# First stage of a vision block: half of the normalising and the shift on GpSimd

## Chip, core and metric

One core of a Trainium2 chip runs the whole program. The core's engines work from queues of their own and meet only at semaphores: TensorE (PE, matrix products and transposes), VectorE (DVE), ScalarE (ACT), GpSimd (POOL) and SyncE (SP, here only issues transfers). The metric is the time of one execution on the device in microseconds; lower is better.

## What is computed

The input `x` has 256 channels and 96 x 96 = 9216 positions. Every position is normalised over its channels, a frequency filter and a 1x1 convolution give a gate, a second 1x1 convolution gives the values, and a mixture-of-experts layer with eight experts follows. The part that matters here is the first line:

```python
def _ln_c(v, eps=1e-6):
    m = jnp.mean(v, axis=1, keepdims=True)
    s = jnp.var(v, axis=1, keepdims=True)
    return (v - m) / jnp.sqrt(s + eps)

x = x + _L0_conv_ref(_ln_c(x), Wq, bq, Wk, bk, Wv, bv)      # inside: a = abs(x); per channel
t = _to_tokens(x)                                            # minimum and maximum of a over all
t = t + _L0_ffn_ref(_ln_t(t), gate_w, gate_b, w1, b1, w2, b2)  # positions, then the filter
```

The filter needs each channel's minimum and maximum over all positions, so nothing behind the first stage starts before all of the image is normalised.

## The kernel before

The image is cut into 18 chunks (`NCH`) of 512 positions. A chunk is four tiles (`CT`) of 128 positions on the partitions by 256 channels in a row. The first stage does for each chunk k:

1. SyncE loads it, channels on the partitions, into one of two work buffers (`load_x`).
2. TensorE transposes it in eight 128x128 pieces so that positions lie on the partitions (`turn_x`, helper line 1168).
3. ScalarE copies it out of PSUM into `xt`, which is kept for the whole program (`keep_x`, L515).
4. VectorE takes sums of each tile (`x_sums`, L709, four instructions) and turns them into mean and variance `mv` (`x_gather`, L715).
5. ScalarE takes the root of the variance (`x_deviation`, L527), VectorE the reciprocal `rstd` (`x_inverse`, L722) and then `shift` = -mean x rstd (`x_offset`, L727).
6. ScalarE computes rstd x value + shift for each of the four tiles into the third or fourth work buffer (`x_normalised`, L532).
7. TensorE transposes the result back (`turn_f`, helper line 1176), ScalarE copies it into `fc` (`keep_f`, L519).
8. VectorE reduces it to the greatest and smallest magnitude (`greatest`, L750, `smallest`, L754).

The order on each engine is written by hand. `pipeline(engine, n, turn, stages)` runs through slots s = 0, 1, ...; in slot s each listed step works on chunk s - lag, in the order of the list. The first six slots and the last three are written out, the twelve between are a hardware loop of two slots per turn. ScalarE's list is (0, keep_x), (1, x_deviation), (2, keep_f), (1, x_normalised); VectorE's is x_sums of chunk s-1, greatest of s-3, x_gather of s-1, smallest of s-3, x_inverse and x_offset of s-1; TensorE's is turn_x of s and turn_f of s-2. Buffers with two numbers alternate by k mod 2, and the waits for chunk k-2 protect them.

GpSimd makes a few constant tables at the start and is then idle until `x_turned` says that the transposes of chunk 15 are done. Then it issues eight transfers of 1.59 MB each that fill the table of expert slots with blank rows (L449). SyncE's queue loads the table `basis_f` behind the last chunk of `x`, and then the first tables of the wave stage.

Behind the stage come a quantising stage with forward sums (to about 139 us), the wave stage with the query convolution (from 142 us; GpSimd adds two squares there, L456, and VectorE splits the root into `hi` and `lo`, L849 and L851), the values with routing, the experts, and the final sum.

Of the kernel before, what the change touches and what calls it, by code (L numbers as in the profile page):

```python
# [20 lines left out]
F32 = mybir.dt.float32  # L21
# [4 lines left out]
ALU = mybir.AluOpType  # L26
# [3 lines left out]
C, H, W = 256, 96, 96  # L30
HW = H * W
P = 128
KC = C // P
NT = HW // P
CT = 4
# [13 lines left out]
ROWS = 12288  # L49
BLANK = 12  # L50
NOWHERE = 1 << 20
PERIOD = 24576 // P
# [19 lines left out]
def past(k, n):  # L72

    return not isinstance(k, int) or k >= n
# [35 lines left out]
def program(nc, x, wT, b_qv, gate_w, gate_b, w1, w2, b12T, fwd, inv, out):  # L110
    ctx = ExitStack()
    with ctx:
        def sem(name):
            return ctx.enter_context(nc.semaphore(name))

        def sb(name, shape, dt, where=ctx):
            return where.enter_context(nc.sbuf_tensor(name, shape, dt))
# [57 lines left out]
        rstd = [sb(f"rstd{b}", [P, CT], F32, one) for b in range(2)]  # L175
        shift = [sb(f"shift{b}", [P, CT], F32, one) for b in range(2)]
        eps = sb("eps", [P, 2], F32, one)
        std = [sb(f"std{b}", [P, CT], F32, one) for b in range(2)]
# [62 lines left out]
        shift2_done = sem("shift2_done")  # L241
        f_ready = sem("f_ready")
        f_turned = sem("f_turned")
        f_kept = sem("f_kept")
        ranged = sem("ranged")
        range_steps = sem("range_steps")
        magnitudes = sem("magnitudes")
# [171 lines left out]
        def _(pool):  # L419
# [26 lines left out]
            pool.wait_ge(made, MADE)  # L446
            pool.wait_ge(x_turned, NCH - 2)
            for q in range(ROWS // P // BLANK):
                pool.dma_start(slot_rows.rearrange("(p r) c -> p r c", p=P)[:, q * BLANK:(q + 1) * BLANK, :],  # L449
                               blank[:, :, :].broadcast_to([P, BLANK, ROW])).then_inc(blanks, 16)  # L450

            def power(k, m, over):
# [49 lines left out]
        def _(act):  # L502
# [25 lines left out]

            def normalise(k, b, tile):

                for j in range(CT):
                    last = act.activation(tile(j), xt[:, bass.ds(k * CT + j, 1), :].rearrange("p j c -> p (j c)"),  # L532
                                          ACT.Identity, bias=shift[b][:, j:j + 1], scale=rstd[b][:, j:j + 1])
                return last

            def x_normalised(k, m, over):
                hold(act, shift_done, k + 1, held)
                if past(k, 2):
                    hold(act, f_turned, k - 1, held)
                normalise(k, m, lambda j: work_jc[2 + m][:, j, :]).then_inc(f_ready, 1)  # L540

# [38 lines left out]
            def u_normalised(k, m, over):  # L580
                hold(act, shift2_done, k + 1, held)
                if past(k, 3):
                    hold(act, scattered[m % 3], over(3) * (16 * CT), held)
                normalise(k, m % 2, lambda j: ut[:, m % 3 * CT + j, 0:C]).then_inc(u_ready, 1)

# [120 lines left out]
        def _(dve):  # L706
# [34 lines left out]

            def x_inverse(k, m, over):
                inverse(k, m, std_done, rstd_done, f_ready)

            def x_offset(k, m, over):
                offset(k, m, rstd_done, shift_done)

# [9 lines left out]
            def split_biases(k, m, over):  # L757
                if isinstance(k, int) and k == 0:
# [10 lines left out]

            pipeline(dve, NCH, 2, [(1, split_biases), (1, x_sums), (3, greatest), (1, x_gather), (3, smallest),  # L770
                                   (1, x_inverse), (1, x_offset)])


# [387 lines left out]
        def _(pe):  # L1161
# [23 lines left out]

            def turn_f(k, m, over):
                pe.wait_ge(f_ready, k + 1)
                if past(k, 2):
                    pe.wait_ge(f_kept, k - 1)
                to_planar(4 + 2 * m, lambda j: work_jc[2 + m][:, j, :]).then_inc(f_turned, 1)  # L1190
# [297 lines left out]
```

## Time and profile before

| | us |
|---|---|
| median of 3 runs | 983.82 (980.69 to 985.75) |
| the profiled execution | 983.97 |
| its span, first to last instruction | 982.0 |
| busy in the span: TensorE / VectorE / ScalarE / GpSimd | 853.2 / 699.7 / 623.8 / 245.5 |
| first stage, from the span's start to its last reduction | about 100 |

Rows are read so: in the timeline a row begins with start and length in us, then engine, line, operation, written and read tile, shape and count; brackets hold the idle time ahead and what ended it. "issue" there means that the profile shows nothing that the engine waited for. In a table by groups the busy time and the mean length of one instruction stand behind the bar, and behind the next bar the idle time before the group. DVE is VectorE, ACT ScalarE, POOL GpSimd, PE TensorE. A row of windows lists the busy time and count of each engine, then the granted clock of TensorE as a share of full speed, the mean share of the DMA engines and their rate. Merged rows of several instructions have a length that is less than the sum of the single ones, since neighbours overlap.

### The profile page before, as it was taken

The numbers are of one execution on the slowest core, as the hardware profiler recorded it, in microseconds if no ns is written. First come the engines' busy times: TensorE is split into PE (matmuls) and PEld (weight loads), VectorE is DVE, ScalarE is ACT, GpSimd is POOL, SyncE is SP. The second block draws the span as 40 slices with busy tenths as digits, with TensorE's granted clock in tenths as the row PEclk, the third lists the DMA queues.
The fourth block names the chain that finished last, engine by engine and source line by source line (L and its number), as shares of the span: only waits on it lengthen the run. The fifth ranks groups of instructions, "written<-read, shape, count | busy, mean of one in ns | idle before, by whom it ended". The sixth has DMA issues, their size and how long they took to land.

```text
span 982.0 us, 16258 instructions
## 1 busy us (share of the span) xinstructions
PE 853.2 (87%) x4958; PEld 566.7 (58%) x4958; DVE 699.7 (71%) x1595; ACT 623.8 (64%) x962; POOL 245.5 (25%) x222
## 2 busy tenths in 40 slices
PE   4664669999999986999999999999999999999465
PEld 4553547888988875555555555545555555554264
DVE  5887866898888973576776777767767777654553
ACT  6887857662444452687686776866867867776233
POOL 1003006650465653011111121211111222211300
PEclk9776887999999976999999999999999999999765
DMA  6339954620232114414033051151230421000099
GB/s 182 110 107 255 239 123 164 206 76 1 93 122 73 65 51 114 105 38 123 22 90 92 1 158 42 24 156 21 84 105 20 144 55 42 16 1 20 26 386 357
DMA packets 58537, 100.89 MB, mean 103 GB/s; under 512 B 6422, under 2 KB 37194, under 8 KB 58344
## 3 DMA queue, kind: packets, MB, share of 16 engines
q1 hardware_dynamic: 38936, 50.91, 17.8%
q0 software_dynamic: 13664, 38.93, 13.7%
q10 hardware_dynamic: 5872, 10.29, 2.7%
q8 instruction: 27, 0.44, 0.2%
q14 instruction: 38, 0.31, 0.1%
HBM read 51.76 MB, written 53.47 MB: 107 GB/s over the span
## 4 chain that ended last, share of the span: by engine, by line
PE 62%; DVE 11%; ACT 9%; issue 8%; DMA 6%; POOL 2%; ACTq 1%; SPq 1%; DVEq 0%; POOLq 0%
PE banks L1357 20%; PE banks L1340 20%; PE banks L1176 4%; PE banks L1301 4%; PE banks L1240 4%; DMA y_in<-token_y 3%; ACT work L532 3%; PE banks L1168 2%; PE banks L1370 2%; PE banks L1293 2%; DMA slot_rows<-ut,slot 2%; DVE y L1091 2%; DVE hi L849 1%; POOL slot_rows L471 1%; DVE peaks L980 1%
## 5 line engine op out<-in xcount | busy, mean ns | idle before, releaser
L1357 PE MATMUL banks<-h_hl,w_hl 128*128 128x480 f16 x1152 | 264.1, 366 | 11.6 <-DVE y L1091 11.6
L1340 PE MATMUL banks<-x_hl,w_hl 128*128 128x480 f16 x1152 | 264.5, 366 | 0.0
L635 ACT ACTIVATE h_hl<-banks,b_here,units 128x480 f16<-128x480 f32 x192 | 144.1, 751 | 136.8 <-PE banks L1340 132.8
L1082 DVE TENSOR_TENSOR h_hl<-h,h_hl 128x480 f16<-128x480 f32 x192 | 125.7, 655 | 136.7 <-ACT h L636 133.1
L482 POOL DMA_INDIRECT token_y<-y_rows,number x96 | 104.7, 1091 | 440.9 <-DVE y_rows L1109 421.8
L1357 PEld LDWEIGHTS banks<-h_hl,w_hl 128*128 128x128 f16 x1152 | 111.2, 98 | 137.1 <-issue 19.8
L1340 PEld LDWEIGHTS banks<-x_hl,w_hl 128*128 128x128 f16 x1152 | 112.7, 98 | 106.7 <-issue 0.2
L636 ACT ACTIVATE h<-banks,b_here,units 128x480 f32<-128x480 f32 x192 | 142.7, 743 | 0.0
L471 POOL DMA_INDIRECT slot_rows<-ut,slot x72 | 79.5, 1104 | 81.7 <-DVE slot L972 65.2
L1301 PE MATMUL banks<-wv,fc 128*128 128x256 f32 x288 | 74.8, 389 | 0.0
L1168 PE MATMUL banks<-ident,work 128*128 128x128 f32 x288 | 50.0, 331 | 22.0 <-DMA work<-in_x 8.0
L456 POOL TENSOR_TENSOR work<-work,ut 128x1024 f32<-128x1024 f32 x18 | 43.1, 2392 | 88.5 <-ACT ut L570 63.8
L1240 PE MATMUL banks<-wq_hl,hi 128*128 128x256 f32 x288 | 59.4, 298 | 1.7 <-DVE lo L851 1.7
L532 ACT ACTIVATE ut<-xt,shift,rstd 128x256 f32<-128x256 f32 x72 | 37.4, 590 | 36.1 <-DMA slot_rows<-ut,slot 32.1
L1176 PE MATMUL banks<-ident,work 128*128 128x128 f32 x144 | 27.0, 349 | 36.2 <-ACT work L532 36.2
L709 DVE BATCH_NORM_STATS2 bn<-xt 128x6 f32<-128x256 f32 (+1 forms) x144 | 54.9, 417 | 4.7 <-issue 4.5
L1168 PEld LDWEIGHTS banks<-ident,work 128*128 128x128 f32 x288 | 42.2, 174 | 25.0 <-issue 21.8
L1301 PEld LDWEIGHTS banks<-wv,fc 128*128 128x128 f32 x288 | 50.0, 193 | 4.9
L1176 PE MATMUL banks<-ident,total 128*128 128x128 f32 x144 | 29.9, 385 | 25.3 <-DVE total L1154 16.8
L1240 PEld LDWEIGHTS banks<-wq_hl,hi 128*128 128x128 f32 x288 | 46.8, 195 | 5.0 <-DVE lo L851 1.8
L656 ACT ACTIVATE y_rows<-banks,prob 120x256 f32<-120x256 f32 x96 | 40.2, 471 | 10.8 <-PE banks L1370 8.6
L1033 DVE SCALAR_TENSOR_TENSOR w_hl<-w_raw,units,w_hl 128x512 f16<-128x512 f32 x64 | 46.7, 746 | 0.2
(154 smaller groups left out, 1374.7 us busy)
## 6 DMA issues: line engine op xcount, KB each, us to landing
w_raw<-in_w SPq DMA_DIRECT2D x16, 1024.0 KB, 5.8
slot_rows<-ut POOLq DMA_DIRECT2D x8, 1590.0 KB, 35.2
rows<-slot_rows SPq DMA_DIRECT2D x24, 496.9 KB, 7.1
work<-in_x SPq DMA_DIRECT2D x18, 512.0 KB, 3.6
token_y<-ut POOLq DMA_DIRECT2D x6, 1536.0 KB, 7.1
y_in<-token_y SPq DMA_DIRECT2D x18, 512.0 KB, 11.0
out_dram<-planar ACTq DMA_DIRECT2D x18, 512.0 KB, 6.3
ut<-in_inv SPq DMA_DIRECT2D x18, 96.0 KB, 2.0
```

Of the source, the lines that this page charges most:

```text
L471: pool.indirect_dma_start(out=slot_rows[:, :], out_offset=bass.IndirectOffsetOnAxis(slot[m % 3][:, j:j + 1], 0), in_=ut[:, m % 3 * CT + j, ...
L482: pool.indirect_dma_start(out=token_y[:, :], out_offset=bass.IndirectOffsetOnAxis(number[m % PAIR][:, j:j + 1], 0), in_=y_rows[m % 2][:, j ...
L532: last = act.activation(tile(j), xt[:, bass.ds(k * CT + j, 1), :].rearrange("p j c -> p (j c)"), ACT.Identity, bias=shift[b][:, j:j + 1], ...
L635: act.activation(h_hl[f % 4][:, 0, :], part, ACT.Relu, bias=bias, scale=unit)
L636: act.activation(h32[f % 2][:, :], part, ACT.Relu, bias=bias, scale=unit).then_inc(h_ready, 1)
L1082: dve.tensor_tensor(part[:, 1, :], h32[f % 2][:, :], part[:, 0, :], ALU.subtract).then_inc(h_lo, 1)
L1168: last = pe.transpose(tokens_of(bank)[:, j, u * P:(u + 1) * P], src[:, u, j * P:(j + 1) * P], ident[:, :])
L1176: last = pe.transpose(banks[:, bank + u, j * P:(j + 1) * P], src(j)[:, u * P:(u + 1) * P], ident[:, :])
L1240: pe.matmul(out_tile, a[:, u, :], w[:, b, u, :], start=n == 0, stop=False)
L1301: pe.matmul(o, fc[:, u, bass.ds(k * CHUNK + j * P, P)], wv[:, u, :], start=u == 0, stop=False)
L1340: last = pe.matmul(o, w1_hl[b][:, wp, u, f * P:(f + 1) * P], x_hl[m % 2][:, xp, u, :], start=n == 0, stop=n == 5)
L1357: last = pe.matmul(banks[:, 3 + u, 0:STEP], w2_hl[b][:, wp, f, u * P:(u + 1) * P], part[:, hp, :], start=f == 0 and wp + hp == 0, stop=f = ...
```

## The change

GpSimd takes over the shift and the first two of the four tiles of step 6. It computes minus the mean into a new small tile `below` and multiplies it with `rstd`; both ScalarE and GpSimd wait for that `shift_done`. GpSimd's tiles are counted by a new semaphore `f_part`, for which TensorE's `turn_f` waits beside `f_ready`, and for which VectorE's `x_inverse` waits before it overwrites `rstd`. VectorE's `x_offset` is gone. The blank writes stay behind the transposes of chunk 15: three of the eight are issued behind GpSimd's tiles of chunks 15, 16 and 17, the other five after them. The second layer normalisation of the program, which uses the same helper `normalise`, keeps all four tiles on ScalarE and its shift on VectorE.

```diff
@@ GpSimd
-            pool.wait_ge(x_turned, NCH - 2)
-            for q in range(ROWS // P // BLANK):
+            def x_offset(k, m, over):
+                pool.wait_ge(mv_done, k * CT + CT)
+                if past(k, 1):
+                    pool.wait_ge(shift_done, k)
+                pool.tensor_scalar(below[:, :], mv[m][:, :, 0], -1.0, None, ALU.mult).then_inc(lowered, 1)
+                pool.wait_ge(rstd_done, k + 1)
+                pool.wait_ge(lowered, k + 1)
+                if past(k, 2):
+                    pool.wait_ge(f_ready, k - 1)
+                pool.tensor_tensor(shift[m][:, :], below[:, :], rstd[m][:, :], ALU.mult).then_inc(shift_done, 1)
+
+            def x_part(k, m, over):
+                pool.wait_ge(shift_done, k + 1)
+                if past(k, 2):
+                    pool.wait_ge(f_turned, k - 1)
+                for j in range(POOL_TILES):
+                    last = pool.tensor_scalar(work_jc[2 + m][:, j, :],
+                                              xt[:, bass.ds(k * CT + j, 1), :].rearrange("p j c -> p (j c)"),
+                                              rstd[m][:, j:j + 1], shift[m][:, j:j + 1], ALU.mult, ALU.add)
+                last.then_inc(f_part, 1)
+
+            def blank_slots(q):
                 pool.dma_start(slot_rows.rearrange("(p r) c -> p r c", p=P)[:, q * BLANK:(q + 1) * BLANK, :],
                                blank[:, :, :].broadcast_to([P, BLANK, ROW])).then_inc(blanks, 16)
+
+            def blank_rows(k, m, over):
+                if k == NCH - 3:
+                    pool.wait_ge(x_turned, NCH - 2)
+                if k >= NCH - 3:
+                    blank_slots(k - (NCH - 3))
+
+            unrolled(NCH, 2, [(1, x_offset), (1, x_part), (1, blank_rows)])
+            for q in range(3, ROWS // P // BLANK):
+                blank_slots(q)
@@ ScalarE
-                normalise(k, m, lambda j: work_jc[2 + m][:, j, :]).then_inc(f_ready, 1)
+                normalise(k, m, lambda j: work_jc[2 + m][:, j, :], range(POOL_TILES, CT)).then_inc(f_ready, 1)
@@ VectorE
             def x_inverse(k, m, over):
+                if past(k, 2):
+                    dve.wait_ge(f_part, k - 1)
                 inverse(k, m, std_done, rstd_done, f_ready)
-
-            def x_offset(k, m, over):
-                offset(k, m, rstd_done, shift_done)
@@ VectorE, order of the stage
             pipeline(dve, NCH, 2, [(1, split_biases), (1, x_sums), (3, greatest), (1, x_gather), (3, smallest),
-                                   (1, x_inverse), (1, x_offset)])
+                                   (1, x_inverse)])
@@ TensorE
             def turn_f(k, m, over):
+                pe.wait_ge(f_part, k + 1)
                 pe.wait_ge(f_ready, k + 1)
```

On VectorE, one slot in the part written out ahead of the loop, with the first row of the next slot. Before:

```order
L709 BN_STATS bn<-xt 128x6 [waits mv_done,x_kept]
L709 BN_STATS bn<-xt 128x6 x3
L750 TENSOR_REDUCE most<-fc 128x2 [waits f_kept]
L715 BN_AGGR mv<-bn 128x2 [waits bn_done,shift_done]
L715 BN_AGGR mv<-bn 128x2 x3
L754 TENSOR_REDUCE least<-fc 128x2
L722 RECIPROCAL rstd<-std 128x4 [waits f_ready,std_done]
L727 SCALAR_TENSOR_TENSOR shift<-mv,rstd 128x4 [waits rstd_done]
L709 BN_STATS bn<-xt 128x6 [waits mv_done,x_kept]
```

The same place of the changed kernel, whose lines are numbered some 35 higher:

```order
L744 BN_STATS bn<-xt 128x6 [waits mv_done,x_kept]
L744 BN_STATS bn<-xt 128x6 x3
L784 TENSOR_REDUCE most<-fc 128x2 [waits f_kept]
L750 BN_AGGR mv<-bn 128x2 [waits bn_done,shift_done]
L750 BN_AGGR mv<-bn 128x2 x3
L788 TENSOR_REDUCE least<-fc 128x2
L757 RECIPROCAL rstd<-std 128x4 [waits f_ready,std_done,f_part]
L744 BN_STATS bn<-xt 128x6 [waits mv_done,x_kept]
```

The shift has left the slot, and with it the wait for the reciprocal that stands just ahead of it; the next slot's sums follow the reciprocal directly.

On GpSimd, from the last of the constants to the first additions of the wave stage (`ut` holds the blank row, `slot_rows` the table that it fills). Before:

```order
L439 AFFINE_SELECT tri<-tri 128x128
L441 MEMSET ut 128x1
L443 MEMSET reset 128x8
L449 DMA slot_rows<-ut 128x12x265 [waits x_turned,made]
L449 DMA slot_rows<-ut 128x12x265 x7
L456 TENSOR_TENSOR work<-work,ut 128x1024 [waits squared] x2
```

In the changed kernel, chunks 15 and 16 and the first small operations of chunk 17:

```order
L456 TENSOR_SCALAR below<-mv 128x4 [waits shift_done,mv_done]
L461 TENSOR_TENSOR shift<-below,rstd 128x4 [waits f_ready,lowered,rstd_done]
L468 TENSOR_SCALAR work<-xt,rstd,shift 128x256 [waits f_turned,shift_done]
L468 TENSOR_SCALAR work<-xt,rstd,shift 128x256
L474 DMA slot_rows<-ut 128x12x265 [waits x_turned]
L456 TENSOR_SCALAR below<-mv 128x4 [waits shift_done,mv_done]
L461 TENSOR_TENSOR shift<-below,rstd 128x4 [waits f_ready,lowered,rstd_done]
L468 TENSOR_SCALAR work<-xt,rstd,shift 128x256 [waits f_turned,shift_done]
L468 TENSOR_SCALAR work<-xt,rstd,shift 128x256
L474 DMA slot_rows<-ut 128x12x265
L456 TENSOR_SCALAR below<-mv 128x4 [waits shift_done,mv_done]
L461 TENSOR_TENSOR shift<-below,rstd 128x4 [waits f_ready,lowered,rstd_done]
```

Each chunk has four instructions on GpSimd now, and the blank writes stand one by one behind the tiles of a chunk.

## Rows read from the trace of the kernel before

**Rows 1.** Groups by line, first 140 us; behind the bars busy us and mean ns, then idle us.

```profile
L532 ACT ACTIVATE work<-xt,shift,rstd 128x256 f32 (+1 forms) x72 | 37.1, 589 | 0.4 <-DVE shift L727 0.4
L1176 PE MATMUL banks<-ident,work 128*128 128x128 f32 x144 | 27.0, 349 | 36.2 <-ACT work L532 36.2
```

**Rows 2.** Timeline of the loop, 45 to 56 us: start, length, engine, line, operation.

```profile
45.20 1.41 DVE L709 BATCH_NORM_STATS2 bn<-xt 128x6 f32 x4 [0.24 <-issue]
45.80 2.06 ACT L532 ACTIVATE work<-xt,shift,rstd 128x256 f32 x4
...
47.99 1.09 PE L1176 MATMUL banks<-ident,work 128*128 128x128 f32 x8 [2.44 <-ACT work L532]
...
49.94 1.41 DVE L709 BATCH_NORM_STATS2 bn<-xt 128x6 f32 x4 [0.54 <-issue]
50.20 2.06 ACT L532 ACTIVATE work<-xt,shift,rstd 128x256 f32 x4
...
52.40 1.96 PE L1176 MATMUL banks<-ident,work 128*128 128x128 f32 x8 [1.89 <-ACT work L532]
...
54.38 1.41 DVE L709 BATCH_NORM_STATS2 bn<-xt 128x6 f32 x4 [0.24 <-issue]
54.57 1.02 ACT L519 ACTIVATE fc<-banks 128x1024 f32 x1 [1.20 <-PE banks L1176]
55.49 1.08 ACT L532 ACTIVATE work<-xt,shift,rstd 128x256 f32 x2
```

**Rows 3.** Timeline of VectorE alone, one whole slot and the next one's start.

```profile
83.04 1.41 DVE L709 BATCH_NORM_STATS2 bn<-xt 128x6 f32 x4 [0.24 <-issue]
84.37 1.20 DVE L750 TENSOR_REDUCE most<-fc  x1
85.48 0.37 DVE L715 BATCH_NORM_AGGREGATE mv<-bn 128x2 f32<-128x6 f32 x4
85.77 1.19 DVE L754 TENSOR_REDUCE least<-fc  x1
86.87 0.17 DVE L722 RECIPROCAL rstd<-std 128x4 f32<-128x4 f32 x1
87.07 0.16 DVE L727 SCALAR_TENSOR_TENSOR shift<-mv,rstd 128x4 f32<-128x4 f32 x1
87.32 1.41 DVE L709 BATCH_NORM_STATS2 bn<-xt 128x6 f32<-128x256 f32 x4
```

**Rows 4.** A window: busy us of each engine, granted clock, DMA share, GB/s.

```profile
90.00:98.00 8.00, 3.94 (x16) 3.14 (x16) 3.83 (x8) 4.18 (x8) 0.00 (x0) 0.50 1.03 242
```

**Rows 5.** Timeline of the stage's start (chunk 3's sums) and end (chunk 17).

```profile
20.93 1.40 DVE L709 BATCH_NORM_STATS2 bn<-xt 128x6 f32<-128x256 f32 x4
...
93.09 2.06 ACT L532 ACTIVATE work<-xt,shift,rstd 128x256 f32<-128x256 f32 x4
...
95.21 1.97 PE L1176 MATMUL banks<-ident,work 128*128 128x128 f32 x8 [3.07 <-ACT work L532]
97.22 1.02 ACT L519 ACTIVATE fc<-banks 128x1024 f32<-128x1024 f32 x1 [2.06 <-PE banks L1176]
```

**Rows 6.** Wave stage: two rows of the timeline, one of a tile (min/median/max ns).

```profile
162.60 2.36 POOL L456 TENSOR_TENSOR work<-work,ut 128x1024 f32<-128x1024 f32 x1 [1.91 <-DVE lo L851]
...
163.49 1.23 DVE L856 TENSOR_REDUCE m<-banks 128x32 f32<-128x1024 f32 x1 [1.04 <-PE banks L1242]
...
L849 DVE CAST hi<-work x18: 682/1440/2046, 150.0 to 224.3; 128x1024 fp32r<-128x1024 f32 x18
```

**Rows 7.** Timeline of GpSimd's constants at the program's start.

```profile
1.25 0.32 POOL L423 MEMSET ut<- 128x265 f32 x1
...
3.42 0.29 POOL L439 TENSOR_SCALAR_AFFINE_SELECT tri<-tri 128x128 bf16<-128x128 bf16 x1
```

**Rows 8.** Blank writes on the timeline, and windows where their transfers end.

```profile
74.59 8.35 POOL L449 DMA_DIRECT2D slot_rows<-ut  x8 [70.80 <-PE banks L1168]
...
130.00:135.00 5.00, 3.38 (x38) 3.15 (x39) 4.44 (x6) 4.37 (x6) 0.00 (x0) 1.00 1.00 220
135.00:138.00 3.00, 2.32 (x32) 1.89 (x31) 2.64 (x4) 0.00 (x0) 0.00 (x0) 1.00 0.24 61
```

More of the change, by code:

```diff
@@ L50 @@
 BLANK = 12
+POOL_TILES = 2
 NOWHERE = 1 << 20
@@ L176, in program @@
         shift = [sb(f"shift{b}", [P, CT], F32, one) for b in range(2)]
+        below = sb("below", [P, CT], F32, one)
+        sb("below_gap", [P, 4], F32, one)
         eps = sb("eps", [P, 2], F32, one)
@@ L242, in program @@
         f_ready = sem("f_ready")
+        f_part = sem("f_part")
         f_turned = sem("f_turned")
@@ L245, in program @@
         ranged = sem("ranged")
+        lowered = sem("lowered")
         range_steps = sem("range_steps")
@@ L527, in deviation, with normalise @@
                 act.activation(std[b][:, :], mv[b][:, :, 1], ACT.Sqrt, bias=eps[:, n:n + 1]).then_inc(done, 1)
-            def normalise(k, b, tile):
-                for j in range(CT):
+            def normalise(k, b, tile, tiles):
+                for j in tiles:
                     last = act.activation(tile(j), xt[:, bass.ds(k * CT + j, 1), :].rearrange("p j c -> p (j c)"),
@@ L583, in u_normalised @@
                     hold(act, scattered[m % 3], over(3) * (16 * CT), held)
-                normalise(k, m % 2, lambda j: ut[:, m % 3 * CT + j, 0:C]).then_inc(u_ready, 1)
+                normalise(k, m % 2, lambda j: ut[:, m % 3 * CT + j, 0:C], range(CT)).then_inc(u_ready, 1)
             def keep_u(k, m, over):
```

## The prediction

> **What bounds the kernel now.** I read the page's head first (span 982.0 us of a run of 983.97 us, so 1.97 us lie outside the span), then the groups of instructions of the first 140 us, since the change touches only the first stage, and last the timeline there. The stage runs one chunk per slot, 18 chunks, and ends when the last copy into `fc` and the two reductions behind it are done, about 100 us into the span. The groups give ScalarE's normalisation 72 instructions of 589 ns, and TensorE 36.2 us of waiting for it in 18 waits [rows 1]. That makes ScalarE look like the bound. The timeline says more. In a quick slot the normalisation starts come at 45.80 and 50.20, 4.40 us apart, while VectorE's own sums start at 45.20, 49.94 and 54.38, that is 4.74 and 4.44 apart, mean 4.59 [rows 2]. So VectorE has no room left either: in a slot outside the loop it still takes 4.28 us from 83.04 to 87.32 with no pause inside, and in the loop a pause marked "issue" of 0.24 or 0.54 us stands before each slot [rows 2, 3]. The third limit is a ring: normalise (50.20), transposes (52.40, 1.96 us), copy into `fc` (54.57), next normalise (55.49): 5.29 us, where the transposes of the slot before took 1.09 us [rows 2]. The transposes are long where the granted clock is at its lower level, 1.2 of 2.4 GHz (0.50 from 90 to 98 us, where they also take 1.97) [rows 4, 5]. On the whole the sums of chunk 3 start at 20.93 and those of chunk 17 at 87.32: 66.39 us for 14 slots, 4.74 each [rows 3, 5].
>
> **ScalarE's part.** Two of four tiles leave it. Two normalisations take 1.08 us where four take 2.06 [rows 2], so 0.98 us go from each slot. The quick slot of 4.40 becomes 3.42, and the ring at the low clock 5.29 - 0.98 = 4.31.
>
> **VectorE's part.** The shift leaves it. In the slot at 83.04 the reciprocal starts at 86.87 and takes 0.17, the shift ends at 87.23, and the next sums start at 87.32 [rows 3]. With sums 0.04 behind the reciprocal, as the shift was (0.03), they start at 87.08: 0.24 us go, and the slot is 4.04. The loop's pause averages 0.31 us (4.59 less 4.28). If it stays, the slot is 4.35. It may go: the shift waits for the reciprocal's end, so nothing behind it can be prepared, while the reciprocal's own wait is fulfilled under the long reduction ahead of it. The wait for `f_part` that is added to the reciprocal asks for chunk k-2, done a slot before; I cost it at nothing. The cover is the 1.19 us reduction ahead of it; without that cover it would be a few hundredths per slot, as between reciprocal and shift.
>
> **The new slot.** The larger of the limits is 4.04 to 4.35 (VectorE) or 4.31 (ring, low clock), ScalarE at 3.42 has 0.9 us of room. I take 4.30: the ring where the clock is low, VectorE with most of its pause where it is high. 14 x (4.74 - 4.30) = 6.2 us. Bounds: 14 x 0.70 = 9.8 with VectorE at 4.04, and 14 x 0.29 = 4.1 with 4.45, if both limits alternate as they do now.
>
> **Ramp and end.** Before chunk 3's sums lie two normalisations in a row on the path; each loses 0.98, but the loads of `x` also bind there. Bounds 0.5 and 2.0; I take 1.0. At the end VectorE is no cover: from its last sums to the last copy into `fc`, 87.32 to 97.22, the path goes through the normalisations of chunks 16 and 17 (the latter 93.09 to 95.15, transposes from 95.21) [rows 3, 5]. Twice 0.98 is 2.0 us, bounds 1.5 and 2.2.
>
> **GpSimd's part.** Each slot gets four instructions: minus the mean (128x4), the shift (128x4), two tiles (128x256). None is in the trace. A memset of 265 columns takes 0.32 us, an affine select of 128 columns 0.29, and the sum of two 128x1024 tiles 2.36 [rows 6, 7]. By these a tile costs from 0.3 us to a quarter of 2.36, 0.6; the farthest bound is 2.36 itself. I take 0.5, about twice the select. The two small ones I set at 0.15 each (both small and large ends cost nothing until the sum nears a slot; see below). The negation runs as soon as the mean is there, under VectorE's reduction. The shift takes the place of VectorE's 0.16 [rows 3], and its handover is like that from ScalarE to TensorE, 0.13 (47.86 to 47.99) [rows 2]; so the normalisation starts about 0.1 later relative to the reciprocal. In the steady slots the 0.9 us of room hide it; at the end it counts twice, 0.2 at most, inside the bounds above. GpSimd's two tiles (1.0) run beside ScalarE's two (1.08), so TensorE starts when both are there. All four together take 1.3 of 4.3 us. The Trainium skill, "GPSIMD Engine Reference", section 4.1, calls one-input operations on this engine roughly line-rate; with its 1.2 GHz (section 1) a tile would be, as an estimate, 0.2 us and something for the start, which would leave the sum as it is.
>
> **The blank writes.** Their eight issues sat at 74.59 on GpSimd. Now three stand each behind the tiles of chunks 15 to 17 and five after them. An issue is about 1.05 us of engine, behind the tiles, and the next slot's small operation is 2 us away: nothing waits. The transfers of 13 MB end later or earlier, and what could meet them is the wave stage. Before, the DMA share falls to 0.24 in 135 to 138 us [rows 8], and that stage starts at 142.10, 6.5 us behind. After, the first write goes out at about 77 instead of 74.6, and the table `basis_f`, which shared the engines with it, is ahead of it; with 240 GB/s the 13 MB need 54 us, to 131, while the stage starts at 133. Margin about 2 us and no cost; if it is overdrawn, the loads of 96 KB that feed that stage come late, 1 to 3 us.
>
> **The sum.** 6.2 + 1.0 + 2.0 = 9.2 us; 983.97 - 9.2 = 974.8. The profiled run lies 0.15 us above the median of the runs shown (983.82), so 974.6 against that. Everything behind the first stage is a chain without slack that moves up by the same amount. Bounds: 9.8 + 2.0 + 2.2 = 14.0 gives 969.8, 4.1 + 0.5 + 1.5 = 6.1 gives 977.7.
>
> **Rival 1, slower: VectorE is held while GpSimd reads.** In the wave stage VectorE's cast `hi` takes 682 ns at least and 2046 at most [rows 6], the long ones where GpSimd's 2.36 us addition runs: a lock between the two is real here. Against it for this stage: the reduction at 163.49 takes its usual 1.23 us wholly inside GpSimd's addition of 162.60 to 164.96 [rows 6]; but it reads PSUM, whereas the sums and reductions of this stage read SBUF. No row shows that kind beside a reading GpSimd. If each of the four instructions holds VectorE for its length, 1.3 us, the slot is 4.35 + 1.3 = 5.65, and 14 x 0.91 = 12.7 us are lost, less 2 to 3 of ramp and end: 994. It decides from where the holding passes 0.6 us a slot (4.35 + 0.6 = 4.74 + 3.0/14). Chance 0.10.
> The Trainium skill states both sides. "Perfetto Trace Analysis", section Optimizing Scalar/DVE Operations, warns that GPSIMD and DVE share an SBUF read port, so that moving work between them might not help: by it this rival. "SBUF — State Buffer", section Who interferes with whom, says that a DVE instruction with at most one SBUF input, outside the 2-port modes, does not contend: by it 974.6. The reduction that kept its 1.23 us agrees with the second as far as it goes.
>
> **Rival 2, no change: handovers or part of the holding eat the slots.** VectorE held for 0.3 to 0.6 us per slot, or a shift that reaches ScalarE late. The second path is ScalarE's deviation 0.3, reciprocal 0.17, GpSimd's shift L, normalisation 1.08, copy 1.0 and four handovers, 0.5: 3.05 + L. It binds only from L = 1.3, and gives back everything at L = 1.7, against 0.16 now. Either gives 979 to 984, middle 982. Chance 0.15.
>
> **Rival 3, slower: GpSimd sets the pace.** It decides when a tile takes over 1.9 us (2 x 1.9 + 0.5 = 4.3). At 2.36, as long as an operation of four times the columns with two inputs, the slot is 5.2: 14 x 0.46 = 6.4 lost, plus 2 at the end for tiles that arrive late, less 1: 991. Chance 0.03.
>
> **Rival 4: it doesn't do what it says.** ScalarE's tiles do go, but VectorE was as near to the bound. If VectorE keeps its pause and the ring gets no better clock, the gain is the lower bound of the forecast, 977.7; that is in the forecast's own range.
>
> **How the numbers follow.** Forecast 0.72, rivals 0.10, 0.15 and 0.03. About 0.5% (4.9 us) is what a measurement of this kernel can tell from no change. The forecast's bounds 969.8 to 977.7 lie wholly beyond it, rival 2 within it, rivals 1 and 3 beyond it on the other side: faster 0.71, same 0.16, slower 0.13. The range goes from 969.5 through rival 2 up to 983: that leaves out 0.13 above and a little below.
>
> **What will show it.** Right: VectorE's sums every 4.0 to 4.4 us; normalisation x36 on ScalarE with its idle time now put down to GpSimd's shift; transposes waiting for ScalarE or GpSimd far less than 36.2 us; the last copy into `fc` near 88; sums and reductions at 1.41 and 1.2 us as before; tiles on GpSimd of 0.3 to 0.6. Wrong: longer sums or reductions (rival 1), a tile over 1.9 us (rival 3), a shift over 1.3 us behind the reciprocal (rival 2), or a wave stage waiting for its table loads.

## The result, and the profile after

| | before | after |
|---|---|---|
| median, us | 984.67 (980.69 to 985.75, 4 runs) | 968.39 (967.0 to 970.27, 4 runs) |
| ratio | | 0.9838, 95% interval 0.982 to 0.9856 |
| profiled execution, us | 983.97 | 970.27 |
| its span, us | 982.0 | 968.5 |

The change makes the kernel 16.3 us faster by the medians. The forecast of 974.6 had the direction and the place, but its gain of 9.2 us is under 60% of the measured one, and its range ended at 969.5, 1.1 us above the measured time.

The groups of instructions of the changed kernel's first 130 us (busy us and mean ns, then idle us and what ended it) show who waits for whom now:

```profile
L744 DVE BATCH_NORM_STATS2 bn<-xt 128x6 f32 (+1 forms) x72 | 25.0, 408 | 0.2
L1210 PE MATMUL banks<-ident,work 128*128 128x128 f32 x144 | 23.7, 317 | 29.6 <-ACT work L567 25.0 <-POOL work L468 4.6
...
L784 DVE TENSOR_REDUCE most<-fc (+1 forms) x18 | 21.7, 1206 | 2.6 <-ACT fc L554 2.6
L788 DVE TENSOR_REDUCE least<-fc (+1 forms) x18 | 21.4, 1190 | 0.0
L468 POOL TENSOR_SCALAR work<-xt,rstd,shift 128x256 f32<-128x256 f32 x36 | 19.6, 554 | 1.9
L567 ACT ACTIVATE work<-xt,shift,rstd 128x256 f32 (+1 forms) x36 | 19.6, 591 | 3.5 <-POOL shift L461 3.2 <-issue 0.2
...
L562 ACT ACTIVATE std<-mv,eps 128x4 f32<-128x4 f32 x18 | 5.3, 297 | 5.1 <-DVE mv L750 5.1
L456 POOL TENSOR_SCALAR below<-mv 128x4 f32<-128x4 f32 x18 | 4.0, 222 | 27.7 <-DVE mv L750 27.6
L461 POOL TENSOR_TENSOR shift<-below,rstd 128x4 f32<-128x4 f32 x18 | 3.6, 199 | 16.8 <-DVE rstd L757 16.8
```

TensorE still waits 29.6 us for the tiles [rows 1 had 36.2]. That wait no longer says who is the bound: VectorE's sums (0.2 us) and its second reduction wait nowhere, and its other waits, 2.6 us for the copy into `fc` and 1.7 for the root, lie at the stage's start and end. From 20 to 75 us VectorE is busy for 54.85 of 55.00 us. ScalarE and GpSimd wait for VectorE's mean. The timeline of the loop shows the slot:

```profile
42.59 1.41 DVE L744 BATCH_NORM_STATS2 bn<-xt 128x6 f32 x4
...
46.42 0.17 DVE L757 RECIPROCAL rstd<-std 128x4 f32<-128x4 f32 x1
46.50 1.37 DVE L744 BATCH_NORM_STATS2 bn<-xt 128x6 f32 x4
46.67 0.20 POOL L461 TENSOR_TENSOR shift<-below,rstd 128x4 f32<-128x4 f32 x1 [0.96 <-DVE rstd L757]
46.97 1.09 POOL L468 TENSOR_SCALAR work<-xt,rstd,shift 128x256 f32<-128x256 f32 x2
47.16 1.09 ACT L567 ACTIVATE work<-xt,shift,rstd 128x256 f32 x2 [0.39 <-POOL shift L461]
...
48.48 1.97 PE L1210 MATMUL banks<-ident,work 128*128 128x128 f32 x8 [1.54 <-ACT work L567]
...
50.49 1.40 DVE L744 BATCH_NORM_STATS2 bn<-xt 128x6 f32 x4
50.65 1.02 ACT L554 ACTIVATE fc<-banks 128x1024 f32 x1 [0.95 <-PE banks L1210]
...
51.57 1.08 ACT L567 ACTIVATE work<-xt,shift,rstd 128x256 f32 x2
```

The sums in these lines start 3.91 and 3.99 us apart with no pause in brackets, against 4.44 and 4.74 with pauses of 0.24 and 0.54 in [rows 2]. They start 0.08 us behind the reciprocal's start; in [rows 3] the reciprocal took 0.20 to the shift and the shift 0.25 to the sums.

The stage's start and end (chunk 3's sums; chunk 17's sums, tiles, transposes and copy):

```profile
19.00 1.38 DVE L744 BATCH_NORM_STATS2 bn<-xt 128x6 f32<-128x256 f32 x4
...
74.18 1.37 DVE L744 BATCH_NORM_STATS2 bn<-xt 128x6 f32<-128x256 f32 x4
...
78.54 1.09 POOL L468 TENSOR_SCALAR work<-xt,rstd,shift 128x256 f32<-128x256 f32 x2
78.92 1.08 ACT L567 ACTIVATE work<-xt,shift,rstd 128x256 f32<-128x256 f32 x2
...
80.10 1.94 PE L1210 MATMUL banks<-ident,work 128*128 128x128 f32 x8 [2.14 <-POOL work L468]
82.08 1.02 ACT L554 ACTIVATE fc<-banks 128x1024 f32<-128x1024 f32 x1 [2.08 <-PE banks L1210]
```

With [rows 3] and [rows 5] this gives the account up to the last copy into `fc`, in us:

| term | predicted | measured |
|---|---|---|
| start, to chunk 3's sums | 1.0 | 20.93 - 19.00 = 1.9 |
| 14 slots | 14 x (4.74 - 4.30) = 6.2 | 66.39 - 55.18 = 11.2 (3.94 a slot) |
| end, chunk 17's sums to the last copy | 2.0 | 9.90 - 7.90 = 2.0 |
| sum | 9.2 | 15.1 |

The wave stage starts at 127.3 instead of 142.10, 14.8 us sooner, and the spans differ by 13.5, so 1.3 us are lost again behind it. The final sum's additions begin 14.5 us sooner (918.8 instead of 933.3) and its last one only 13.4 (959.0 instead of 972.4), so about 1.1 of it is lost in that stage; why is not shown. The medians differ by 16.3; their runs spread over 5.1 us before and 3.3 after, and the account above explains the profiled pair, not the 2.8 us between it and the medians.

### The profile page after: what moved, and what is told of

Same layout as the page of the kernel before. It is cut to its first block, busy times and chain, and to the rows that moved or that the text cites. A ratio compares the mean times of both kernels' runs of the same rounds, so it can differ in the third digit from the quotient of the medians.

```text
span 968.5 us, 16322 instructions
## 1 busy us (share of the span) xinstructions
PE 845.3 (87%) x4958; PEld 558.4 (58%) x4958; DVE 696.0 (72%) x1577; ACT 608.4 (63%) x926; POOL 272.4 (28%) x294
## 4 chain that ended last, share of the span: by engine, by line
PE 60%; DVE 11%; issue 7%; DMA 6%; ACT 6%; POOL 2%; DVEq 0%; ACTq 0%; POOLq 0%; SPq 0%
PE banks L1392 20%; PE banks L1375 20%; PE banks L1336 4%; PE banks L1275 3%; DMA out_dram<-planar 3%; PE banks L1405 2%; PE banks L1328 2%; PE banks L1202 2%; PE banks L1210 2%; DVE hi L883 2%; DMA slot_rows<-ut,slot 2%; DVE y L1125 2%; POOL slot_rows L506 1%; DVE peaks L1014 1%; ACT h L671 1%
## 5 line engine op out<-in xcount | busy, mean ns | idle before, releaser
L1202 PE MATMUL banks<-ident,work 128*128 128x128 f32 x288 | 45.6, 311 | 20.6 <-DMA work<-in_x 7.8
L1202 PEld LDWEIGHTS banks<-ident,work 128*128 128x128 f32 x288 | 37.9, 161 | 23.5 <-issue 20.6
L1210 PE MATMUL banks<-ident,work 128*128 128x128 f32 x144 | 23.7, 317 | 29.6 <-ACT work L567 25.0
## 6 DMA issues: line engine op xcount, KB each, us to landing
y_in<-token_y SPq DMA_DIRECT2D x18, 512.0 KB, 11.5
```

Of the source, the lines that this page charges most:

```text
L1202: last = pe.transpose(tokens_of(bank)[:, j, u * P:(u + 1) * P], src[:, u, j * P:(j + 1) * P], ident[:, :])
L1210: last = pe.transpose(banks[:, bank + u, j * P:(j + 1) * P], src(j)[:, u * P:(u + 1) * P], ident[:, :])
```

## The experiments

Theory A: VectorE is the bound, and most of what the prediction missed is the pause ahead of each slot. It is register work of the loop (computing the addresses and counts of the next turn, and its branch) that can't be prepared while the queue stands at a wait that is fulfilled late, here the shift's wait for the reciprocal just ahead of it. Theory B: the pause was a hidden wait for ScalarE, and it went because ScalarE has less to do. "Slot" below is the time from chunk 3's sums to chunk 17's, divided by 14; it is 4.74 before and 3.94 after. Each kernel was timed against the kernel before in the same session (984.2 in the first, 985.0 in the others). The changed kernel itself was timed only in the session of the result, so differences to its 968.39 us go across sessions; there the ratios in brackets, each to the kernel before, are the surer measure (the changed kernel's is 0.9838).

**The wait put back.** The dead operation writes a tile that nobody reads.

```diff
+            def dead_shift(k, m, over):
+                dve.wait_ge(rstd_done, k + 1)
+                dve.scalar_tensor_tensor(dead[:, :], mv[m][:, :, 0], -1.0, rstd[m][:, :], ALU.mult, ALU.mult
+                                         ).then_inc(dead_done, 1)
-                                   (1, x_inverse)])
+                                   (1, x_inverse), (1, dead_shift)])
```

> The changed kernel, with VectorE's shift put back as a dead operation: it waits for VectorE's own reciprocal and writes a tile that nobody reads. Theory A (the pause of 0.24 or 0.54 us ahead of each slot of the loop comes from that wait, which keeps the rest of the queue from being prepared): VectorE's slot in the loop goes from 3.94 back to about 4.55 us, with 'issue' pauses ahead of the sums; twelve loop slots x 0.6 plus the others x 0.3 make about 9 us, 977. Theory B (the pause was a hidden wait for ScalarE, which is gone because ScalarE has less to do): no pause, only 0.16 to 0.2 us of work per slot, 17 x 0.2 = 3 us, 971.5.

Measured: 976.58 us (ratio 0.9919, 0.989 to 0.9948), slot 4.52. The timeline of VectorE has the pauses again:

```profile
45.58 0.17 DVE L760 RECIPROCAL rstd<-std 128x4 f32<-128x4 f32 x1
45.78 0.16 DVE L787 SCALAR_TENSOR_TENSOR dead<-mv,rstd 128x4 f32<-128x4 f32 x1
46.48 1.41 DVE L747 BATCH_NORM_STATS2 bn<-xt 128x6 f32 x4 [0.54 <-issue]
...
50.31 0.17 DVE L760 RECIPROCAL rstd<-std 128x4 f32<-128x4 f32 x1
50.52 0.16 DVE L787 SCALAR_TENSOR_TENSOR dead<-mv,rstd 128x4 f32<-128x4 f32 x1
50.92 1.41 DVE L747 BATCH_NORM_STATS2 bn<-xt 128x6 f32 x4 [0.24 <-issue]
```

ScalarE and GpSimd have the same work as in the changed kernel here, so theory B falls. Two slots make one turn of the loop, and the slot that begins a turn, behind the branch, is the one with 0.54.

**The operation without the wait.** The same dead operation, on operands that are ready.

```diff
-                dve.wait_ge(rstd_done, k + 1)
-                dve.scalar_tensor_tensor(dead[:, :], mv[m][:, :, 0], -1.0, rstd[m][:, :], ALU.mult, ALU.mult
+                dve.scalar_tensor_tensor(dead[:, :], mv[m][:, :, 0], -1.0, mv[m][:, :, 0], ALU.mult, ALU.mult
```

> The same dead operation with the same shape, but it reads the mean twice and does not wait for the reciprocal. Theory A: no pause, slot 4.05 to 4.15 us, 970 to 972. Theory B: the same. If this one shows the pauses too, it is the small operation as such, not its wait, that costs them, and the time is 977 as with the wait.

Measured: 969.53 us (0.9841, 0.9822 to 0.9859), slot 4.01, no pause, and half a microsecond under the expectation:

```profile
47.22 0.17 DVE L760 RECIPROCAL rstd<-std 128x4 f32<-128x4 f32 x1
47.30 0.13 DVE L786 SCALAR_TENSOR_TENSOR dead<-mv 128x4 f32<-128x4 f32 x1
47.35 1.40 DVE L747 BATCH_NORM_STATS2 bn<-xt 128x6 f32 x4
```

A small VectorE operation costs 0.07 us of slot here; the same operation behind its own engine's result costs 0.58. The two medians are 7.1 us apart.

**Only the tiles.** GpSimd's `x_offset` is taken out and VectorE's is put back; GpSimd keeps its two tiles.

```diff
-            unrolled(NCH, 2, [(1, x_offset), (1, x_part), (1, blank_rows)])
+            unrolled(NCH, 2, [(1, x_part), (1, blank_rows)])
-                                   (1, x_inverse)])
+                                   (1, x_inverse), (1, x_offset)])
```

> Only the tiles move: GpSimd normalises two of four tiles, the shift stays on VectorE behind its reciprocal. Theory A: VectorE sets the slot with its pauses as before, 4.59 in the loop, about 977 to 978, a little under half of the gain. Theory B: slots of 4.2 us, 972. If ScalarE alone was the bound of the kernel before, nearly the whole gain stays, 969.

Measured: 977.19 us (0.9919, 0.9899 to 0.9939), slot 4.52, with 4.5 us of "issue" in 12 pauses ahead of VectorE's sums. That is a little under half of the gain.

**Only the shift.** GpSimd's `x_part` and the waits for it are taken out; ScalarE does all four tiles.

```diff
-            unrolled(NCH, 2, [(1, x_offset), (1, x_part), (1, blank_rows)])
+            unrolled(NCH, 2, [(1, x_offset), (1, blank_rows)])
-                normalise(k, m, lambda j: work_jc[2 + m][:, j, :], range(POOL_TILES, CT)).then_inc(f_ready, 1)
+                normalise(k, m, lambda j: work_jc[2 + m][:, j, :], range(CT)).then_inc(f_ready, 1)
```

> Only the shift moves to GpSimd, all four tiles stay on ScalarE. Both theories: ScalarE sets the slot at 4.4 us where TensorE's clock is high, and the ring of normalising, transposing and copying back 5.3 where it is low, so 4.5 to 4.7 us a slot and 980 to 984, with no pauses on VectorE by theory A. If VectorE alone was the bound of the kernel before, nearly the whole gain stays, 970.

Measured: 984.41 us (0.999, 0.9976 to 1.0004), slot 4.73: no gain. So neither half alone gives the result: 7 us for the tiles, nothing for the shift, 16 for both. What ScalarE and the ring allow with four tiles (4.73 a slot here) and what VectorE allows with its pause (4.52 in "only the tiles") lie 0.21 us apart. One part of the expectation failed: of VectorE's twelve pauses only three went. Its timeline shows where they stay:

```profile
48.97 0.18 DVE L747 RECIPROCAL rstd<-std 128x4 f32<-128x4 f32 x1 [0.31 <-ACT std L552]
49.67 1.40 DVE L734 BATCH_NORM_STATS2 bn<-xt 128x6 f32 x4 [0.52 <-issue]
...
53.50 0.17 DVE L747 RECIPROCAL rstd<-std 128x4 f32<-128x4 f32 x1
53.79 1.40 DVE L734 BATCH_NORM_STATS2 bn<-xt 128x6 f32 x4
```

Where the reciprocal has waited for ScalarE, the pause of 0.52 follows; where it hasn't, there is none in brackets. The same holds in the whole loop: a pause stands wherever ScalarE's root ends later than VectorE's second reduction, in four slots by less than 0.1 us, so that the brackets show no wait. Where the root ends 0.25 us earlier, 0.29 us or less lie between reciprocal and sums. So the late wait need not be one for VectorE's own result. It has to stand close ahead of the sums, though: see "TensorE's transposes twice" below.

**The shift later, still on VectorE.** As "only the tiles", with the shift behind the next chunk's sums.

```diff
-            pipeline(dve, NCH, 2, [(1, split_biases), (1, x_sums), (3, greatest), (1, x_gather), (3, smallest),
-                                   (1, x_inverse), (1, x_offset)])
+            pipeline(dve, NCH, 2, [(1, split_biases), (1, x_sums), (2, x_offset), (3, greatest), (1, x_gather), (3, smallest),
+                                   (1, x_inverse)])
```

> As tiles_only (GpSimd two tiles, shift on VectorE), but VectorE runs the shift behind the next chunk's sums instead of right behind its reciprocal. The wait for the reciprocal is long fulfilled there. If the pause comes from waits that are fulfilled late and stand ahead of prepared work, VectorE's slot is 4.05 to 4.15 us without pauses; the shift is 1.4 us later, ScalarE's path of shift, normalising, copy and deviation then needs about 4.1 us itself, so some pauses may come back: 971 to 975, against 977.2 of tiles_only. If the pause belongs to the small operation or to the loop's branch, 977 or more.

Measured: 979.89 us (0.9943, 0.9922 to 0.9964), slot 4.53. My expectation of 971 to 975 missed by 4.9 us or more. The timeline shows the path that I had put at 4.1 us:

```profile
51.75 0.17 DVE L746 RECIPROCAL rstd<-std 128x4 f32<-128x4 f32 x1
51.96 1.41 DVE L733 BATCH_NORM_STATS2 bn<-xt 128x6 f32 x4
53.28 0.15 DVE L751 SCALAR_TENSOR_TENSOR shift<-mv,rstd 128x4 f32<-128x4 f32 x1
...
53.72 1.09 ACT L556 ACTIVATE work<-xt,shift,rstd 128x256 f32 x2 [0.80 <-DVE shift L751]
...
54.72 1.00 ACT L539 ACTIVATE xt<-banks 128x1024 f32 x1
...
55.62 0.28 ACT L551 ACTIVATE std<-mv,eps 128x4 f32<-128x4 f32 x1
...
56.00 0.18 DVE L746 RECIPROCAL rstd<-std 128x4 f32<-128x4 f32 x1
...
56.70 1.40 DVE L733 BATCH_NORM_STATS2 bn<-xt 128x6 f32 x4 [0.52 <-issue]
```

From reciprocal to reciprocal the path through the late shift, two tiles, copy and root takes 4.25 us, even in this slot that begins without a pause. That is longer than VectorE's own 4.11 (the order written out, below), so the reciprocal waits for ScalarE by 0.14 us, too short for the brackets, and the pause follows. Eight of the twelve pauses stay, and the reduction now waits for the copy into `fc` too (3.9 us in all, against 0.5 in "only the tiles"). The slots gain nothing, and the last copy comes 2.7 us later (92.83 against 90.17), nearly all of it at the stage's start and end, where nothing covers the later shift.

**One tile and three tiles on GpSimd.**

```diff
-POOL_TILES = 2
+POOL_TILES = 1
```

The other kernel has 3 there.

> The changed kernel with one tile on GpSimd instead of two. ScalarE's own work per slot is 4.40 - 0.5 = 3.9 us, as long as VectorE's 3.94, and the ring at the low clock 5.29 - 0.5 = 4.8. If only VectorE counts: 969 to 970 (0.5 us for the end). If the ring at the low clock counts as the prediction had it, 971 to 975.

> The changed kernel with three tiles on GpSimd. GpSimd has 3 x 0.55 + 0.42 = 2.1 us of work per slot, under 3.94. If VectorE sets the slot and is not held by GpSimd's reads: same slots of 3.94, the end 0.5 to 1 us later because GpSimd's three tiles last longer than two of ScalarE: 968.5 to 970. If reads of GpSimd hold VectorE, its slot grows by up to 0.55 us: 976.

Measured: one tile 974.87 us (0.9893, 0.9874 to 0.9913), slot 4.22; three tiles 970.54 us (0.9854, 0.9837 to 0.9872), slot 3.98. With one tile the ring of normalising, transposing and copying back counts again: single slots of 4.1 to 5.2 us stand between slots of 3.9. It doesn't count alone: where the ring delays ScalarE's root, VectorE's pause comes back, 2.1 us in six pauses. In two of them the root ends 0.22 us ahead of VectorE's second reduction and the pause is 0.49, in two it ends 0.55 ahead and the pause is 0.16 or 0.15, together 0.71 each time: the loop's work seems to run under the reduction as soon as the root is there, and only its rest shows. With three tiles VectorE keeps its pace, and TensorE waits for GpSimd instead of ScalarE (28.8 us); the median is half a microsecond above the expectation. Two tiles has the lowest ratio of the three sizes, but its interval (0.982 to 0.9856) and that of three tiles overlap, so between these two the runs don't decide.

**TensorE's transposes twice.** A ring that is long in every slot, at the high clock too.

```diff
             def turn_f(k, m, over):
+                to_planar(4 + 2 * m, lambda j: work_jc[2 + m][:, j, :])
                 to_planar(4 + 2 * m, lambda j: work_jc[2 + m][:, j, :]).then_inc(f_turned, 1)
```

> The changed kernel with TensorE's eight transposes of turn_f issued twice, the second overwriting the first with the same values. The ring of normalising, transposing and copying back grows to 3.42 + 1.09 = 4.5 us at the high clock in every slot, which is what the prediction took for the low clock (4.3) a little over. Theory C (the ring binds as soon as it is longer than VectorE's slot and stays so): slots of 4.5, 14 x 0.57 + 2 at the end = 10 us more, 978. Theory D (a long ring is covered by the room between the engines even when it lasts): slots 3.94, 970 to 971.

Measured: 981.15 us (0.9955, 0.9938 to 0.9972), slot 4.40. Theory C holds: the ring sets the slot. The last copy into `fc` comes at 90.26, 8.2 us later than in the changed kernel, of which 6.4 are slots; theory C gave 10 in all. The median is 13 us higher (by the ratios 11.5), 3 us over the expectation, and why the later stages, which the edit leaves alone, lose the rest is not shown. The granted clock was 1.00 from 20 to 92 us. The ring in the timeline, 47.80 to 52.20:

```profile
47.80 1.08 ACT L567 ACTIVATE work<-xt,shift,rstd 128x256 f32 x2
...
48.09 1.22 DVE L784 TENSOR_REDUCE most<-fc  x1 [0.30 <-ACT fc L554]
...
49.11 1.96 PE L1210 MATMUL banks<-ident,work 128*128 128x128 f32 x16 [1.58 <-ACT work L567]
...
51.28 1.02 ACT L554 ACTIVATE fc<-banks 128x1024 f32 x1 [1.26 <-PE banks L1210]
52.20 1.08 ACT L567 ACTIVATE work<-xt,shift,rstd 128x256 f32 x2
```

Sixteen transposes at the high clock last as long (1.96) as eight at the low one in [rows 2], and the ring is 4.40 us. So the prediction's ring is real and its length was right within 0.1. It sets the pace here, where the transposes are long in every slot. VectorE's first reduction waits for the copy in every slot of the loop (0.28 to 0.52 us), and no "issue" pause follows: a late wait costs nothing extra when long instructions stand between it and the sums.

**GpSimd busy for most of the slot.** Three more tiles per chunk into scratch; the waits that protect `rstd` and `shift` until they are done are left out here.

```diff
                 last.then_inc(f_part, 1)
+                if past(k, 1):
+                    pool.wait_ge(idle_done, 3 * k)
+                for j in range(3):
+                    pool.tensor_scalar(idle_out[:, j, :],
+                                       xt[:, bass.ds(k * CT + j, 1), :].rearrange("p j c -> p (j c)"),
+                                       rstd[m][:, j:j + 1], shift[m][:, j:j + 1], ALU.mult, ALU.add).then_inc(idle_done, 1)
```

> The changed kernel, with three more tiles normalised on GpSimd per chunk into a tile that nobody reads, behind the two real ones: five tiles and two small operations are 5 x 0.55 + 0.42 = 3.2 us of reading work in each slot of 3.94. Rival 1 of the prediction (VectorE is held while GpSimd reads): VectorE's sums and reductions grow, slot towards 5 to 6, over 980. Against it (this kind of VectorE instruction is not held): sums still 1.4 us, reductions 1.2 us, slots 3.94, 968.5 to 969.5; a small loss is possible where the blank writes go out a little later.

Measured: 970.41 us (0.9852, 0.9829 to 0.9875), slot 3.96. The groups of its first 84 us (VectorE) and 90 us (GpSimd):

```profile
L753 DVE BATCH_NORM_STATS2 bn<-xt 128x6 f32 (+1 forms) x72 | 25.0, 410 | 0.2
L794 DVE TENSOR_REDUCE most<-fc (+1 forms) x17 | 20.5, 1208 | 1.8 <-ACT fc L563 1.7
L798 DVE TENSOR_REDUCE least<-fc (+1 forms) x17 | 20.2, 1190 | 0.0
```

```profile
L478 POOL TENSOR_SCALAR idle_out<-xt,rstd,shift 128x256 f32<-128x256 f32 x54 | 29.2, 554 | 0.0
L471 POOL TENSOR_SCALAR work<-xt,rstd,shift 128x256 f32<-128x256 f32 x36 | 19.6, 554 | 1.9
```

With 90 tiles read by GpSimd beside them, VectorE's sums (410 ns against 408) and reductions (1208 and 1190 against 1206 and 1190) keep their lengths, and so do GpSimd's tiles. GpSimd was busy for 43.6 of the 55 us from 20 to 75. The first rival falls. The median is 1 us over the expectation, and the last copy is 1.5 us later than in the changed kernel (83.54 against 82.08), 1.0 of it at the end, where the extra tiles and a blank write's issue stand ahead of chunk 17's shift.

**VectorE's order written out.** "Only the tiles" again, wait and all, but with constants instead of a loop.

```diff
-            pipeline(dve, NCH, 2, [(1, split_biases), (1, x_sums), (3, greatest), (1, x_gather), (3, smallest),
+            unrolled(NCH, 2, [(1, split_biases), (1, x_sums), (3, greatest), (1, x_gather), (3, smallest),
                                    (1, x_inverse), (1, x_offset)])
```

> As tiles_only (shift on VectorE behind its reciprocal), but VectorE's order of the first stage is written out 18 times instead of looping over two slots, so its instructions carry constants and need no register work. If the pause is register work that waits behind the late wait, it goes although the wait stays: slots of 4.28, twelve times 0.31 = 3.7 us less than tiles_only, 973.5. If it is the wait as such, nothing changes, 977.

Measured: 970.99 us (0.9858, 0.9835 to 0.9882), slot 4.11, against 977.19 with the loop. The shift, behind its wait, and the sums right behind it:

```profile
48.14 0.17 DVE L746 RECIPROCAL rstd<-std 128x4 f32<-128x4 f32 x1
48.34 0.16 DVE L751 SCALAR_TENSOR_TENSOR shift<-mv,rstd 128x4 f32<-128x4 f32 x1
48.42 1.40 DVE L733 BATCH_NORM_STATS2 bn<-xt 128x6 f32<-128x256 f32 x4
```

The wait still costs 0.12 us between reciprocal and shift, but there is no pause. So the pause belongs to the loop, and the late wait only uncovers it. That it is the loop's register work is the likely reading; the profile lists no register or branch instructions that would show it directly. My 4.28 for this slot, from [rows 3], was 0.17 too long: that slot is the loop's last and ends where the loop is left, with 0.25 us from the shift to the sums, here 0.08. Hidden in it was a part of the pause.

**Everything written out.** The changed kernel, with the loops of the first three stages written out; one of nine such lines is shown.

```diff
-            pipeline(act, NCH, 2, [(0, magnitude), (1, scale_half)])
+            unrolled(NCH, 2, [(0, magnitude), (1, scale_half)])
```

> The changed kernel with the first three stages (normalising, quantising, waves) written out on ScalarE, VectorE and TensorE in place of their loops. The first stage can give 12 x 0.08 = 1 us (VectorE's slots are 3.88 where written out, 3.96 in the loop). In the quantising stage the chain shows about 0.7 us of issue time per two chunks, so up to 4 us if that is register work too. 963 to 967 by this; 968.4 if it is something else.

Measured: 968.37 us (0.9836, 0.9813 to 0.9859), slot 3.89, the same as the changed kernel. The slots are 0.8 us shorter in sum, and the wave stage starts at 125.0 instead of 127.3 in the profile, but the median doesn't show it, against an expectation of 963 to 967. Where it goes was not followed. No version tried beats the change.

## Why the prediction was wrong

- **What bounds the kernel** was right: three limits close together, ScalarE, VectorE and the ring. The halves alone (984.41 and 977.19) show that both sides had to be relieved. Whether ScalarE's own 4.40 or the ring held the four-tile kernel more is not separated.
- **The step that failed is "the new slot"**, taken at 4.30 and measured at 3.94, 5.0 of the 5.9 us that were missed up to the last copy. It has two parts. First VectorE: I allowed 4.04 to 4.35 and leaned to the upper end, "with most of its pause". The reason for it to go stood in the text, and it is what the runs show: with the wait 4.52, without 4.01, written out 4.11. And the pause was larger than the 0.31 that I gave it, since I measured it against the slot at 83.04, which I called one outside the loop and which is the loop's last: 4.59 in [rows 2] less 4.11 written out is 0.48. Of that 0.07 is left in the changed kernel (3.96 in the loop, less 3.89), so 0.41 went. So VectorE's floor was not 4.04 but 3.89 written out and 3.94 as measured. The shift itself is 4.11 - 3.89 = 0.22, as predicted (0.24). The 11.2 us are then 12 x 0.41 = 4.9 of pause, 14 x 0.22 = 3.1 of shift, and 3.2 of slots in which VectorE had waited for the others. The run with the wait put back bears the last term out: VectorE has all its old work there and the others are relieved, and 14 slots take 63.25 us against 66.39.
- **The ring was taken as a rate where it was an event.** I put 4.31 for every slot at the low clock. A ring of 4.41 stands in the changed kernel's timeline (47.16 to 51.57), and VectorE's sums went on at 46.50, 50.49 and 54.48 beside it: the reduction that needs the copy comes a slot later. It sets the pace only when it lasts, as with doubled transposes (4.40 per slot), or when it is longer still, as with one tile (4.90 from normalising at 45.93 to normalising at 50.83 there, and slots of 4.22 on the average, pauses included). Seven of the 18 groups of transposes took 1.9 us or more before and three after, two of these at the end, by the timelines; the granted clock was 0.73 of full speed from 20 to 97 us before and 0.85 from 20 to 82 us after.
- **The start** was mis-sized: 1.0 for 1.9, inside its bounds of 0.5 to 2.0. 0.2 us of it are not the change's: VectorE's first sums start at 9.57 instead of 9.79, since the table of biases ahead of them landed sooner.
- **The end** was right, 2.0.
- **GpSimd's part** was right: a tile took 554 ns for 0.5, the shift 199 ns for 0.15, and its handover to ScalarE was hidden. The 0.2 us that the prediction estimated for a tile by the Trainium skill, "GPSIMD Engine Reference", section 4.1, is less than half of the measured length. The room was smaller than it looked, since TensorE waited for GpSimd at the end.
- **The blank writes** cost nothing, but the margin of 2 us was overdrawn: their transfers still filled the DMA engines from 125 to 128 us (share 1.01), when the wave stage had begun at 127.3. Its first table load is issued 2.1 us behind that start, as before, and its last product with the tables starts 15.7 us sooner (198.9 instead of 214.6), so no loss to them shows.
- **Rival 1** (VectorE held by GpSimd's reads) is refuted by the run with five tiles per chunk, for the instructions of this stage. The sentence of the Trainium skill, "SBUF — State Buffer", section Who interferes with whom, that an instruction with one SBUF input outside the 2-port modes does not contend, agrees with it: sums 410 and 408 ns. The warning of the Trainium skill, "Perfetto Trace Analysis", section Optimizing Scalar/DVE Operations, did not come true for these operations. **Rival 2** needed a shift of 1.3 us or a VectorE that is held, **rival 3** a tile of 1.9 us; the shift took 0.2, a tile 0.55, and VectorE was not held. **Rival 4** kept VectorE's pause, and the pause went.
- **The range** ended at 969.5 since I used 4.04 as VectorE's floor together with a start and an end at their bounds. A slot of 3.94 would have put the floor at 983.97 - 11.2 - 2.0 - 2.2 = 968.6, or 968.4 with the 0.15 us between the profiled run and the median: just at the measured median.

## What to carry to other kernels

Look at what stands ahead of an "issue" pause in a loop: if it is a short operation that waits for the one just ahead of it, moving it, or writing the loop out, can be worth more than its own length (with the wait 0.58 us of slot, without it 0.07 here). Read the bound from the engine that waits nowhere, not from the engine that the others wait for, and when two engines are within a few per cent, price both halves together and each alone. A dependency ring longer than the slot can cost nothing when it is long only now and then and its result is used a slot later, as here.

## What the runs showed of the hardware

- What the loop form costs on VectorE, probably its register work, is 0.24 us in one of the two slots and 0.54 in the one at the loop's branch by the brackets. It is all but invisible while the engine is busy with earlier work (0.07 us a slot) and shows behind a wait just ahead that is fulfilled late (4.5 us in 12 pauses with the wait, none without it, none when written out). Behind a late wait with long instructions after it, it doesn't show.
- GpSimd normalises a 128x256 tile in 554 ns, two in a row in 1.09 us, beside ScalarE's 591 and 1.09. The two small operations take 222 and 199 ns.
- VectorE's sums and reductions from SBUF and GpSimd's tile operations run side by side without a change in either's length (410 against 408, 1208 against 1206, 1190 against 1190 and 554 against 554 ns), unlike the cast in [rows 6].
